# A two-layer decoder with routed experts: work moved between the stages around both expert layers

## The chip, the cores and the metric

The kernel runs on one core of a Trainium2 chip, in float32. The metric is the device time of one launch in microseconds, the median of three runs.

## The reference

Two decoder layers; each is self attention, cross attention and a layer of routed experts, each on a layer norm of x with a residual add. There are 16 x 256 = 4096 tokens of 256 numbers. The change touches only the two expert layers. The first has 8 experts, two per token (256 -> 1024 -> 256 with gelu). The second has 64 experts, one per token:

```python
logits = xt @ gate_w.T + gate_b
sel = jnp.argmax(softmax(logits), axis=-1)
order = jnp.argsort(sel)
ys = jax.lax.ragged_dot(xt[order], expert_w, bincount(sel))   # 64 experts of 256 x 256
ys = ys + expert_b[sel[order]]
out = zeros.at[order].set(ys)                                 # added to x
```

## The kernel before

An expert layer is a row of stages, each closed by a barrier: routing (`route`: logits per token, then counts and slots of every token), sending (each token's row is normalised and scattered by GpSimd's indirect DMA to its slot in `sorted_tokens`), tiles (products of the sorted rows with the experts' weights), and combining (the results are gathered by indirect DMA and added to x, which stays in SBUF).
In the first experts, TensorE transposes the up weights beside the routing and the down weights beside the sending; both are stored in DRAM as `up_rows` and `down_rows`, from where the tile stage loads them by expert.
In the second experts all 64 weights lie in SBUF. A tile of 128 rows has four segments of 32 rows, each with its own expert, whose weights VectorE (two segments), ScalarE (one) and GpSimd (one) copy into a ring of three `w_now` buffers. The expert's number is read from a table into a register of the copying engine first.
The second experts' combining also turns the one-hot choice of each tile of tokens, multiplies it with the biases and adds the product to x.

Of the kernel before, what the change touches and what calls it, by code (L numbers as in the profile page):

```python
# [2288 lines left out]
def route(nc, sh, name, experts, top_k, tiles, gate_w, gate_b, slots, weights, table, chosen, beside=None, beside_out=None, load=None, granule=P):  # L2289
# [6 lines left out]
    with ExitStack() as ctx:  # L2296
# [42 lines left out]
        with nc.Block() as block:  # L2339
# [21 lines left out]
            def _(pe):  # L2361
# [39 lines left out]
                over_pairs(pe, pair) if beside else staged(pe, step)  # L2401
# [16 lines left out]
            @block.scalar  # L2418
            def _(act):
                def turned(b, p):  # L2420
                    act.wait_ge(s_tp, b + 1)
                    act.copy(xT[:, p].rearrange("p k s -> p (k s)"), t_ps[p][:]).then_inc(s_t, 1)

                def pair(n):
                    turned(2 * n, 0)
                    turned(2 * n + 1, 1)
                    beside.take(act, n, beside_out)

                def step(b, p, a, m, z):
                    if a:  # L2430
                        turned(b + 2, p)

                over_pairs(act, pair) if beside else staged(act, step)
                if K > 1:
                    act.wait_ge(s_neg, 1)
                    act.activation(expo[:], expo[:], ACT.Exp).then_inc(s_act, 1)
                    act.activation(weights[:].rearrange("p k t -> p (k t)"), weights[:].rearrange("p k t -> p (k t)"),
                                   ACT.Exp).then_inc(s_act, 1)

            @block.vector  # L2440
            def _(dve):
# [29 lines left out]
                if beside:  # L2471
                    normalise(0, 0)
                    normalise(1, 1)
                    over_pairs(dve, pair)
                else:
                    staged(dve, step)
# [74 lines left out]
def over_pairs(engine, pair):  # L2551

    pair(0)
    with engine.Fori(1, BATCH // 2 - 1) as n:
        pair(n)
    pair(BATCH // 2 - 1)

class TurnedWeights:
# [3 lines left out]
    FILLS = 4  # L2563

# [4 lines left out]
    def allocate(self, ps, sem):  # L2569
        self.bank = [ps(f"{self.name}_ps{n}", [P, 512]) for n in range(self.banks)]  # L2570
        self.loaded = [sem(f"{self.name}_loaded{half}") for half in range(2)]
        self.filled, self.drained = sem(f"{self.name}_in_psum"), sem(f"{self.name}_turned")

    def load(self, sp):
        for half in range(2):
            sp.dma_start(*self.half_of(0, half)).then_inc(self.loaded[half], 16)
        with sp.Fori(1, self.experts) as e:
            for half in range(2):
                sp.wait_ge(self.filled, self.FILLS * e + 2 * half - 2)
                sp.dma_start(*self.half_of(e, half)).then_inc(self.loaded[half], 16)  # L2580

    def turn(self, pe, e):
        for n in range(self.FILLS):
            if n % 2 == 0:
                pe.wait_ge(self.loaded[n // 2], 16 * (e + 1))
            if n >= self.banks or not (isinstance(e, int) and e == 0):
                pe.wait_ge(self.drained, self.FILLS * e + n + 1 - self.banks)
            for c in range(4):
                last = pe.transpose(self.bank[n % self.banks][:, c * P:(c + 1) * P], self.block(n, c), self.sh.ident[:])
# [3 lines left out]
class TurnedUp(TurnedWeights):  # L2593

    def half_of(self, e, half):
        chunks = self.w.shape[1] // P
        w = self.w.rearrange("e (c p) d -> p (e c) d", p=P)
        return (self.nat[:, half * chunks // 2:(half + 1) * chunks // 2, :],
                w[:, bass.ds(e * chunks + half * (chunks // 2), chunks // 2), :])  # L2600

    def block(self, n, c):
        return self.nat[:, n // 2 * 4 + c, n % 2 * P:(n % 2 + 1) * P]

    def take(self, act, e, upT):
        for n in range(self.FILLS):
            act.wait_ge(self.filled, self.FILLS * e + n + 1)
            act.copy(upT[:, bass.ds(e, 1), n % 2, n // 2 * 512:(n // 2 + 1) * 512].rearrange("p a d -> p (a d)"),
                     self.bank[n % self.banks][:]).then_inc(self.drained, 1)

class TurnedDown(TurnedWeights):

    def half_of(self, e, half):
# [3 lines left out]
        return self.nat[:, :, cols], w[:, bass.ds(e * chunks, chunks), cols]  # L2619

    def block(self, n, c):
        return self.nat[:, c % 2, (2 * n + c // 2) * P:(2 * n + c // 2 + 1) * P]
# [44 lines left out]
def l0_experts(nc, sh, outer, scratch, rows_of, gate_w, expert_bias, w_up, w_down):  # L2667
# [9 lines left out]
    with ExitStack() as ctx:  # L2677
        sb, ps, sem = alloc(nc, ctx, "e0w")
        upT = sb("upT", [P, E, KC, I])
        downT = sb("downT", [P, E, IC, DIM])  # L2680
        with ExitStack() as prep:
            sb, ps, sem = alloc(nc, prep, "e0p")
            up_nat = sb("up_nat", [P, IC, DIM])
            route(nc, sh, "e0r", E, K, NP, gate_w, expert_bias, slots, weights, table, None,
                  TurnedUp(sh, "up", w_up, up_nat, 2), upT, granule=GROUP)
        with ExitStack() as send:
            sb, ps, sem = alloc(nc, send, "e0s")
            xs = sb("xs", [P, BUFFERS, DIM])
            down_nat = sb("down_nat", [P, KC, I])
            down = TurnedDown(sh, "down", w_down, down_nat, 4)  # L2690
            down.allocate(ps, sem)
            s_rows = sem("rows_written")
            vector, pool = dispatch_programs(nc, sh, sem, K, slots, xs, scratch.tokens, 0)
            per = TILES // E
            with nc.Block() as block:
# [362 lines left out]
def l1_experts(nc, sh, scratch, gate_w, gate_b, expert_w, expert_b, result, sent, gathered):  # L3058
# [8 lines left out]
    with ExitStack() as outer:  # L3067
# [5 lines left out]
        s_ew = sem("experts_loaded")  # L3073

        with ExitStack() as ctx:
# [4 lines left out]
            def load_experts(sp):  # L3080

                per = E // LOADS
                for e in range(0, E, per):
                    sp.dma_start(ew[:, e:e + per].rearrange("p e k d -> p (e k) d"),
                                 expert_w[e:e + per].rearrange("e (k p) d -> p (e k) d", p=P)).then_inc(s_ew, 16)
                sp.dma_start(eb[:], expert_b).then_inc(s_ew, 16)

            route(nc, sh, "e1r", E, K, NT * PER, gate_w, gate_b, slots, None, table, chosen, load=load_experts, granule=SEG)
            with ExitStack() as send:
                sb, ps, sem = alloc(nc, send, "e1s")  # L3090
                xs = sb("xs", [P, BUFFERS, DIM])
                vector, pool = dispatch_programs(nc, sh, sem, K, slots, xs, scratch.tokens, sent)
                with nc.Block() as block:
                    block.gpsimd(pool)
                    block.vector(vector)

                    @block.sync
                    def _(sp):
                        sp.wait_ge(s_ew, 16 * (LOADS + 1))
# [13 lines left out]
            def pick(engine, i, n, g):  # L3113

                e = engine.value_load(table[0:1, bass.ds(i * PER + g, 1)], min_val=0, max_val=E - 1)
                return w_now[:, n % RING, g].rearrange("p k d -> p (k d)"), ew[:, bass.ds(e, 1)].rearrange("p a k d -> p (a k d)")
# [10 lines left out]
            with nc.Block() as block:  # L3127
# [43 lines left out]
                def _(act):  # L3171
# [4 lines left out]
                    def picked(i, n):  # L3176
                        wait_past(act, s_yp, i - RING + 1)
                        act.copy(*pick(act, i, n, 2)).then_inc(s_picked_act, 1)

                    def tile(i, n, turn):  # L3180
                        if not (isinstance(i, int) and i == NT - 1):
                            turned(i + 1, (n + 1) % D)
                            picked(i + 1, (n + 1) % D)
# [3 lines left out]
                    turned(0, 0)  # L3187
                    picked(0, 0)
# [5 lines left out]
                def _(pool):  # L3194
                    def tile(i, n, turn):
                        wait_past(pool, s_yp, i - RING + 1)
                        pool.tensor_copy(*pick(pool, i, n, 3)).then_inc(s_picked_pool, 1)
# [4 lines left out]
                def _(dve):  # L3202
                    def picked(i, n):
                        wait_past(dve, s_yp, i - RING + 1)
                        for g in range(2):
                            last = dve.tensor_copy(*pick(dve, i, n, g))
                        last.then_inc(s_picked_dve, 1)

                    picked(0, 0)

                    def tile(i, n, turn):
                        if not (isinstance(i, int) and i == NT - 1):
                            picked(i + 1, (n + 1) % D)
                        dve.wait_ge(s_yp, i + 1)
                        wait_past(dve, s_st[n % RING], 16 * (D // RING * turn + n // RING))
                        dve.tensor_copy(y[:, n % RING, :], y_ps[n % 2][:, 0:DIM]).then_inc(s_y, 1)

                    over_tiles(dve, tile)

        with ExitStack() as ctx:  # L3220
            sb, ps, sem = alloc(nc, ctx, "e1c")
            y = sb("y", [P, GATHERS, DIM])
            pickT = sb("pickT", [E, 2, P])
            c_ps = [ps(f"c_ps{n}", [P, 512]) for n in range(2)]
            b_ps = [ps(f"b_ps{n}", [P, 512]) for n in range(2)]
            s_got = sh.got
            s_cp, s_c, s_bp, s_sum, s_out = sem("choice_in_psum"), sem("choice_turned"), sem("bias_in_psum"), sem("summed"), sem("stored")
            s_y = sem("result_added")
            dst = result.rearrange("b (t p) d -> p (b t) d", p=P)
            GROUP = 4  # L3230
            with nc.Block() as block:

                @block.gpsimd
                def _(pool):
                    for t in range(TILES):
                        n = t % GATHERS
                        if t >= GATHERS:
                            pool.wait_ge(s_y, t - GATHERS + 1)
# [3 lines left out]
                @block.tensor  # L3242
                def _(pe):
                    for t in range(TILES):
                        if t >= 2:
                            pe.wait_ge(s_c, t - 1)
                        pe.transpose(c_ps[t % 2][0:E, 0:P], chosen[:, t, :], sh.ident[:]).then_inc(s_cp, 1)  # L3247
                        if t >= 2:
                            pe.wait_ge(s_sum, t - 1)
                        pe.wait_ge(s_c, t + 1)  # L3250
                        pe.matmul(b_ps[t % 2][:, 0:DIM], pickT[:, t % 2, :], eb[:], start=True, stop=True).then_inc(s_bp, 1)  # L3251

                @block.scalar
                def _(act):
                    for t in range(TILES):
                        act.wait_ge(s_cp, t + 1)
                        act.copy(pickT[:, t % 2, :], c_ps[t % 2][0:E, 0:P]).then_inc(s_c, 1)  # L3257
# [96 lines left out]
```

## Time and profile before

| | |
|---|---|
| median of 3 runs | 3250.57 us (3248.42 to 3251.58) |
| profiled execution, its time | 3236.67 us |
| profiled execution, its span | 3235.0 us |
| TensorE busy | 81% |
| VectorE busy | 64% |
| ScalarE busy | 44% |
| GpSimd busy | 24% |
| mean granted TensorE clock | 0.888 |

### The profile page before, as it was taken

The numbers are of one execution on the slowest core, as the hardware profiler recorded it, in microseconds if no ns is written. First come the engines' busy times: TensorE is split into PE (matmuls) and PEld (weight loads), VectorE is DVE, ScalarE is ACT, GpSimd is POOL, SyncE is SP. The second block draws the span as 40 slices with busy tenths as digits, with TensorE's granted clock in tenths as the row PEclk, the third lists the DMA queues.
The fourth block names the chain that finished last, engine by engine and source line by source line (L and its number), as shares of the span: only waits on it lengthen the run. The fifth ranks groups of instructions, "written<-read, shape, count | busy, mean of one in ns | idle before, by whom it ended". The sixth has DMA issues, their size and how long they took to land. (4 is left out here: it accounts for less than half of the span.)

```text
span 3235.0 us, 59341 instructions
## 1 busy us (share of the span) xinstructions
PE 2605.1 (81%) x19764; PEld 2168.4 (67%) x19764; DVE 2084.5 (64%) x4411; ACT 1432.6 (44%) x3352; POOL 772.6 (24%) x714
## 2 busy tenths in 40 slices
PE   5978799999743999998079999999996889976177
PEld 4866588888632999997067777777775756645032
DVE  5853689889433777775756666666665567753564
ACT  2520243343310777775444545545453466751041
POOL 0000354454115000001723323333232001110434
PEclk8987899999755999999589999999998989985595
DMA  7000000000248655664300000000002732216143
GB/s 276 0 2 0 1 1 0 0 0 0 65 190 294 266 214 215 223 223 149 104 1 1 1 0 0 0 0 0 0 0 65 229 93 88 89 32 208 68 128 117
DMA packets 165268, 270.56 MB, mean 84 GB/s; under 512 B 21088, under 2 KB 140592, under 8 KB 151856
## 3 DMA queue, kind: packets, MB, share of 16 engines
q1 hardware_dynamic: 144096, 219.84, 20.0%
q0 software_dynamic: 9216, 25.18, 2.4%
q10 hardware_dynamic: 11856, 24.26, 2.0%
q8 instruction: 56, 0.92, 0.1%
q14 instruction: 44, 0.36, 0.0%
HBM read 191.85 MB, written 77.37 MB: 83 GB/s over the span
## 5 line engine op out<-in xcount | busy, mean ns | idle before, releaser
L1558 ACT ACTIVATE a_prob<-a_s_ps,a_ntop 128x256 f32<-128x256 f32 x512 | 235.6, 472 | 356.2 <-DVE a_ntop L1632 356.2
L1607 POOL TENSOR_TENSOR a_prob<-a_prob,a_rden 128x1024 f32<-128x1024 f32 x128 | 242.4, 1894 | 574.4 <-DVE a_rden L1637 574.4
L2173 ACT ACTIVATE x1a_prob<-x1a_st_ps,x1a_mask_now 128x512 f32<-128x512 f32 x256 | 162.4, 687 | 89.5 <-PE x1a_st_ps L2104 87.3
L2227 DVE TENSOR_REDUCE x1a_top<-x1a_s_ps 128x4 f32<-128x1024 f32 x128 | 155.9, 1222 | 71.1 <-PE x1a_s_ps L2088 69.3
L1632 DVE TENSOR_REDUCE a_ntop<-a_s_ps 128x4 f32<-128x1024 f32 x128 | 156.3, 1221 | 68.3 <-PE a_s_ps L1483 68.3
L1145 ACT ACTIVATE x0b_sq<-x0b_f 128x1024 f32<-128x1024 f32 x64 | 67.9, 1060 | 282.0 <-DVE x0b_f L1219 281.9
L2973 POOL DMA_INDIRECT e0c_ya<-sorted_results,e_slots x64 | 68.9, 1076 | 508.6 <-POOLq L2776 489.4
L68 PE MATMUL e0x_up_ps<-e0x_xT_high,e0x_up_w_high 128*128 128x256 f32 x624 | 180.5, 289 | 1.7 <-DVE e0x_up_w_low L2904 1.7
L68 PE MATMUL e0x_up_ps<-e0x_xT_high,e0x_up_w_low 128*128 128x256 f32 x624 | 177.5, 285 | 0.0
L68 PE MATMUL e0x_up_ps<-e0x_xT_low,e0x_up_w_high 128*128 128x256 f32 x624 | 177.4, 284 | 0.0
L68 PE MATMUL e0x_y_ps<-e0x_down_w_high,e0x_hT_high 128*128 128x256 f32 x624 | 176.6, 283 | 0.0
L68 PE MATMUL e0x_y_ps<-e0x_down_w_low,e0x_hT_high 128*128 128x256 f32 x624 | 176.6, 283 | 0.0
L68 PE MATMUL e0x_y_ps<-e0x_down_w_high,e0x_hT_low 128*128 128x256 f32 x624 | 176.6, 283 | 0.0
L1644 DVE COPY a_pT<-a_pT_ps 128x512 f32<-128x512 f32 x256 | 160.9, 670 | 0.7 <-PE a_pT_ps L1492 0.7
L1648 DVE TENSOR_TENSOR a_outT_low<-a_o_ps,a_outT_high 128x256 fp32r<-128x256 f32 x128 | 54.1, 423 | 148.6 <-ACT a_outT_high L1582 148.6
L1503 PE MATMUL a_o_ps<-a_pT,a_v 128*64 128x256 f32 x1024 | 142.7, 401 | 1.2 <-DVE a_outT_low L1648 1.2
L1492 PE MATMUL a_pT_ps<-ident,a_prob 128*128 128x128 f32 x1024 | 140.9, 281 | 0.0
L1658 DVE SCALAR_TENSOR_TENSOR a_kqT_low<-a_fill,a1w_kq_bias,a_kqT_high 128x256 fp32r<-128x256 f32 x256 | 109.3, 478 | 44.4 <-ACT a_kqT_high L1571 44.3
L2918 DVE TENSOR_TENSOR e0x_hT_low<-e0x_h,e0x_hT_high 128x512 fp32r<-128x512 f32 x156 | 104.4, 688 | 37.6 <-ACT e0x_hT_high L2884 37.6
L1492 PEld LDWEIGHTS a_pT_ps<-ident,a_prob 128*128 128x128 f32 x1024 | 110.4, 141 | 18.4 <-issue 1.9
L68 PEld LDWEIGHTS e0x_up_ps<-e0x_xT_high,e0x_up_w_high 128*128 128x128 f32 x624 | 120.6, 193 | 2.1 <-issue 2.1
L2866 ACT CAST e0x_xT_high<-e0x_t_ps 128x512 fp32r<-128x512 f32 x39 | 22.9, 587 | 223.8 <-PE e0x_t_ps L2827 223.8
(571 smaller groups left out, 8620.5 us busy)
## 6 DMA issues: line engine op xcount, KB each, us to landing
e0x_up_raw<-up_rows SPq DMA_DIRECT2D x39, 1024.0 KB, 4.8
e0x_down_raw<-down_rows SPq DMA_DIRECT2D x39, 1024.0 KB, 5.4
x_qk<-head_rows SPq DMA_DIRECT2D x384, 64.0 KB
head_rows<-x1p_rows_out SPq DMA_DIRECT2D x32, 512.0 KB, 3.8
e1w_ew<-in_L_ffn_expert_w_dram SPq DMA_DIRECT2D x8, 2048.0 KB, 18.0
sorted_tokens<-zeros SPq DMA_DIRECT2D x10, 1024.0 KB, 12.4
e0x_xg<-sorted_tokens SPq DMA_DIRECT2D x39, 256.0 KB, 2.8
sorted_results<-e0x_y SPq DMA_DIRECT2D x39, 256.0 KB, 2.2
```

The source lines that it names most:

```text
L68: last = pe.matmul(out, a[x], b[y], start=at == 0, stop=at == n - 1)
L1492: last = pe.transpose(pT_ps[n][:, j, t * P:(t + 1) * P], prob[:, h % RING, n, t, j * P:(j + 1) * P], sh.ident[:])
L1503: last = pe.matmul(o_ps[h % 2][DH * n:DH * (n + 1), 0:SEQ], v[:, j, at:at + DH], pT[:, h % 2, n, j, :], start=j == 0, stop=j == TPB - 1)
L1558: last = act.activation(prob[:, h % RING, n, t, :], s_ps[:, n, t * SEQ:(t + 1) * SEQ], ACT.Exp, bias=ntop[:, h % RING, n, t:t + 1], accum_ ...
L1607: last = pool.tensor_tensor(p, p, scale_of, ALU.mult)
L1632: dve.tensor_reduce(ntop[:, h % RING], s_ps[:].rearrange("p n (t s) -> p n t s", t=TPB), AXIS.X, ALU.max, negate=True).then_inc(s_top, 1)
L1644: dve.tensor_copy(pT[:, h % 2, n], pT_ps[n][:]).then_inc(s_pT, 1)
L1658: last = dve.scalar_tensor_tensor(kqT[1][:, number, side, :], bank[:, side * SEQ:(side + 1) * SEQ], kq_bias[:, side, number:number + 1], k ...
L2173: last = act.activation(prob[:, c % 2, j, 2 * (h % 2):2 * (h % 2) + 2, :], st_ps[:, :, j * SEQ:(j + 1) * SEQ], ACT.Exp, bias=mask_now[:, p ...
L2227: dve.tensor_reduce(dst, s_ps[h % 2][:].rearrange("p n (t s) -> p n t s", t=TPB), AXIS.X, ALU.max).then_inc(s_max, 1)
L2918: dve.tensor_tensor(part[1], h[:, n, :], part[0], ALU.subtract).then_inc(s_hl, 1)
L2973: pool.indirect_dma_start(ya[:, n, j, :], None, scratch.results[0:rows_used, :], bass.IndirectOffsetOnAxis(ap=slots[:, j, t:t + 1], axis=0 ...
```

## The change

Second experts, tiles: each engine reads the registers of a tile before it waits; per tile VectorE copies two and one segments in turn (two tiles ahead instead of one), ScalarE one, GpSimd one and two. Second experts, sending: the bias products and their adds to x run there, in VectorE's case two tiles of tokens late; the bias table is loaded first and has its own semaphore. The combining keeps the gathers, one add per tile, and the stores. First experts, routing: the loop over pairs of batches is written out, VectorE normalises the next pair before it takes the logits of this one, the natural weights have two buffers (`COPIES = 2`, up and down), and ScalarE issues the store of each expert's up rows right after turning it; the sending no longer does.

```diff
 def route(...)
-                over_pairs(pe, pair) if beside else staged(pe, step)
+                if beside:
+                    for n in range(PAIRS):
+                        pair(n)
+                else:
+                    staged(pe, step)
...
                     turned(2 * n + 1, 1)
                     beside.take(act, n, beside_out)
+                    beside.store(act, n, beside_out, *beside_rows)
...
                 def pair(n):
+                    if n < PAIRS - 1:
+                        normalise(2 * n + 2, 0)
+                        normalise(2 * n + 3, 1)
                     take(2 * n, 0)
                     take(2 * n + 1, 1)
-                    if not (isinstance(n, int) and n == PAIRS - 1):
-                        normalise(2 * n + 2, 0)
-                        normalise(2 * n + 3, 1)
...
 class TurnedWeights:
     FILLS = 4
+    COPIES = 2
...
     def load(self, sp):
-        for half in range(2):
-            sp.dma_start(*self.half_of(0, half)).then_inc(self.loaded[half], 16)
-        with sp.Fori(1, self.experts) as e:
+        for e in range(self.experts):
             for half in range(2):
-                sp.wait_ge(self.filled, self.FILLS * e + 2 * half - 2)
-                sp.dma_start(*self.half_of(e, half)).then_inc(self.loaded[half], 16)
+                if e >= self.COPIES:
+                    sp.wait_ge(self.filled, self.FILLS * (e - self.COPIES) + 2 * half + 2)
+                sp.dma_start(*self.half_of(e, half)).then_inc(self.loaded[e % self.COPIES][half], 16)
...
+    def store(self, act, e, upT, rows_of_up, s_rows):
+        act.wait_ge(self.drained, self.FILLS * (e + 1))
+        act.dma_start(rows_of_up[e * P:(e + 1) * P, :], upT[:, e].rearrange("p k i -> p (k i)")).then_inc(s_rows, 16)
...
 def l0_experts(...)
-                    for e in range(E):
-                        act.dma_start(rows_of.up[e * P:(e + 1) * P, :], upT[:, e].rearrange("p k i -> p (k i)")).then_inc(s_rows, 16)
...
 def l1_experts(...)
 # sending
+                    @block.tensor
+                    def _(pe):
+                        pe.wait_ge(s_eb, 16)
...
+                        choice(0)
+                        for t in range(TILES):
+                            if t + 1 < TILES:
+                                choice(t + 1)
+                            pe.wait_ge(s_c, t + 1)
+                            if t >= 2:
+                                pe.wait_ge(s_biased, t - 1)
+                            pe.matmul(b_ps[t % 2][:, 0:DIM], pickT[:, t % 2, :], eb[:], start=True, stop=True).then_inc(s_bp, 1)
...
+                        def add(t):
+                            dve.wait_ge(s_bp, t + 1)
+                            dve.tensor_tensor(sh.x[:, t, :], sh.x[:, t, :], b_ps[t % 2][:, 0:DIM], ALU.add).then_inc(s_biased, 1)
+
+                        vector(dve, lambda t: add(t - LATE) if t >= LATE else None)
+                        for t in range(TILES - LATE, TILES):
+                            add(t)
 # tiles
+            SHARES = dict(dve=((0, 1), (0,)), act=((2,), (1,)), pool=((3,), (2, 3)))
+
+            def copies(engine, who, i, n):
+
+                segments = SHARES[who][n % 2]
+                experts = [engine.value_load(table[0:1, bass.ds(i * PER + g, 1)], min_val=0, max_val=E - 1) for g in segments]
+                return [(w_now[:, n % RING, g].rearrange("p k d -> p (k d)"), ew[:, bass.ds(e, 1)].rearrange("p a k d -> p (a k d)"))
+                        for g, e in zip(segments, experts)]
...
                     def tile(i, n, turn):
-                        if not (isinstance(i, int) and i == NT - 1):
-                            picked(i + 1, (n + 1) % D)
+                        ahead = not (isinstance(i, int) and i >= NT - 2)
+                        pairs = copies(dve, "dve", i + 2, (n + 2) % D) if ahead else None
                         dve.wait_ge(s_yp, i + 1)
                         wait_past(dve, s_st[n % RING], 16 * (D // RING * turn + n // RING))
                         dve.tensor_copy(y[:, n % RING, :], y_ps[n % 2][:, 0:DIM]).then_inc(s_y, 1)
+                        if ahead:
+                            picked(pairs)
 # combining
                         dve.wait_ge(s_got[n], gathered + 16 * (t // GATHERS + 1))
-                        dve.tensor_tensor(sh.x[:, t, :], sh.x[:, t, :], y[:, n, :], ALU.add).then_inc(s_y, 1)
-                        dve.wait_ge(s_y, t + 1)
-                        dve.wait_ge(s_bp, t + 1)
-                        dve.tensor_tensor(sh.x[:, t, :], sh.x[:, t, :], b_ps[t % 2][:, 0:DIM], ALU.add).then_inc(s_sum, 1)
+                        dve.tensor_tensor(sh.x[:, t, :], sh.x[:, t, :], y[:, n, :], ALU.add).then_inc(s_sum, 1)
```

## Rows read from the trace of the kernel before

**Rows 1.** Groups of instructions, 2880 to 3235 us; busy us, mean ns | idle before, releaser.
```profile
L3158 PE MATMUL e1x_y_ps<-e1x_w_now,e1x_xgT 128*32 128x256 f32 x768 | 54.6, 403 | 24.8 <-DVE e1x_w_now L3206 7.0 <-ACT e1x_w_now L3178 6.6 <-DVE e1x_y L3216 5.3
L3206 DVE COPY e1x_w_now<-e1w_ew 128x512 f32 x96 | 51.5, 539 | 34.8 <-issue 33.2
...
L3216 DVE COPY e1x_y<-e1x_y_ps 128x256 f32<-128x256 f32 x48 | 20.1, 419 | 5.1 <-PE e1x_y_ps L3158 4.9
```

**Rows 2.** Stretches of 20 us: length, busy us of PE, PEld, DVE, ACT, POOL; clock, DMA, GB/s.
```profile
880.00:900.00 20.00, 17.28 (x96) 15.61 (x96) 3.48 (x13) 9.02 (x16) 0.00 (x0) 0.67 0.35 111
...
940.00:960.00 20.00, 3.94 (x16) 3.14 (x16) 4.95 (x12) 0.00 (x0) 8.38 (x9) 0.50 0.96 390
...
3175.00:3195.00 20.00, 15.59 (x32) 6.27 (x30) 8.07 (x21) 2.59 (x10) 15.42 (x16) 0.50 0.59 177
```

**Rows 3.** Timeline, end of the first sending: start, duration, instruction [idle before it].
```profile
1034.27 0.96 POOL L2651 DMA_INDIRECT sorted_tokens<-e0s_xs,e_slots  x1 [0.30 <-issue]
1043.28 0.38 SPq L2781 DMA_DIRECT2D e0x_xg<-sorted_tokens  x1
```

More of the change, by code:

```diff
@@ L2286, in doubling_sum, with route @@
     return a
-def route(nc, sh, name, experts, top_k, tiles, gate_w, gate_b, slots, weights, table, chosen, beside=None, beside_out=None, load=None, granule=P):
+def route(nc, sh, name, experts, top_k, tiles, gate_w, gate_b, slots, weights, table, chosen, beside=None, beside_out=None, beside_rows=None, load=None, granule=P):
     E, K = experts, top_k
@@ L2431, in step @@
                         turned(b + 2, p)
-                over_pairs(act, pair) if beside else staged(act, step)
+                if beside:
+                    for n in range(PAIRS):
+                        pair(n)
+                else:
+                    staged(act, step)
                 if K > 1:
@@ L2473, in _ @@
                     normalise(1, 1)
-                    over_pairs(dve, pair)
+                    for n in range(PAIRS):
+                        pair(n)
                 else:
@@ L2548 @@
 WHOLE = float(1 << 23)
[L2551 to L2556, printed above, removed]
 class TurnedWeights:
     FILLS = 4
+    COPIES = 2
     def __init__(self, sh, name, w, nat, banks):
@@ L2570, in allocate @@
         self.bank = [ps(f"{self.name}_ps{n}", [P, 512]) for n in range(self.banks)]
-        self.loaded = [sem(f"{self.name}_loaded{half}") for half in range(2)]
+        self.loaded = [[sem(f"{self.name}{copy}_loaded{half}") for half in range(2)] for copy in range(self.COPIES)]
         self.filled, self.drained = sem(f"{self.name}_in_psum"), sem(f"{self.name}_turned")
     def load(self, sp):
-        for half in range(2):
-            sp.dma_start(*self.half_of(0, half)).then_inc(self.loaded[half], 16)
-        with sp.Fori(1, self.experts) as e:
+        for e in range(self.experts):
             for half in range(2):
-                sp.wait_ge(self.filled, self.FILLS * e + 2 * half - 2)
-                sp.dma_start(*self.half_of(e, half)).then_inc(self.loaded[half], 16)
+                if e >= self.COPIES:
+                    sp.wait_ge(self.filled, self.FILLS * (e - self.COPIES) + 2 * half + 2)
+                sp.dma_start(*self.half_of(e, half)).then_inc(self.loaded[e % self.COPIES][half], 16)
     def turn(self, pe, e):
@@ L2584, in turn @@
             if n % 2 == 0:
-                pe.wait_ge(self.loaded[n // 2], 16 * (e + 1))
-            if n >= self.banks or not (isinstance(e, int) and e == 0):
+                pe.wait_ge(self.loaded[e % self.COPIES][n // 2], 16 * (e // self.COPIES + 1))
+            if n >= self.banks or e > 0:
                 pe.wait_ge(self.drained, self.FILLS * e + n + 1 - self.banks)
             for c in range(4):
-                last = pe.transpose(self.bank[n % self.banks][:, c * P:(c + 1) * P], self.block(n, c), self.sh.ident[:])
+                last = pe.transpose(self.bank[n % self.banks][:, c * P:(c + 1) * P], self.block(e, n, c), self.sh.ident[:])
             last.then_inc(self.filled, 1)
@@ L2598, in half_of, with block @@
         w = self.w.rearrange("e (c p) d -> p (e c) d", p=P)
[L2599 to L2603, printed above, removed]
+        return (self.nat[:, e % self.COPIES, half * chunks // 2:(half + 1) * chunks // 2, :],
+                w[:, e * chunks + half * (chunks // 2):e * chunks + (half + 1) * (chunks // 2), :])
+    def block(self, e, n, c):
+        return self.nat[:, e % self.COPIES, n // 2 * 4 + c, n % 2 * P:(n % 2 + 1) * P]
     def take(self, act, e, upT):
@@ L2607, in take @@
             act.wait_ge(self.filled, self.FILLS * e + n + 1)
-            act.copy(upT[:, bass.ds(e, 1), n % 2, n // 2 * 512:(n // 2 + 1) * 512].rearrange("p a d -> p (a d)"),
-                     self.bank[n % self.banks][:]).then_inc(self.drained, 1)
+            act.copy(upT[:, e, n % 2, n // 2 * 512:(n // 2 + 1) * 512], self.bank[n % self.banks][:]).then_inc(self.drained, 1)
+    def store(self, act, e, upT, rows_of_up, s_rows):
+        act.wait_ge(self.drained, self.FILLS * (e + 1))
+        act.dma_start(rows_of_up[e * P:(e + 1) * P, :], upT[:, e].rearrange("p k i -> p (k i)")).then_inc(s_rows, 16)
 class TurnedDown(TurnedWeights):
@@ L2618, in half_of, with block @@
         cols = slice(half * cols, (half + 1) * cols)
-        return self.nat[:, :, cols], w[:, bass.ds(e * chunks, chunks), cols]
-    def block(self, n, c):
-        return self.nat[:, c % 2, (2 * n + c // 2) * P:(2 * n + c // 2 + 1) * P]
+        return self.nat[:, e % self.COPIES, :, cols], w[:, e * chunks:(e + 1) * chunks, cols]
+    def block(self, e, n, c):
+        return self.nat[:, e % self.COPIES, c % 2, (2 * n + c // 2) * P:(2 * n + c // 2 + 1) * P]
     def take(self, dve, e, downT):
@@ L2680, in l0_experts @@
         downT = sb("downT", [P, E, IC, DIM])
+        s_rows = sem("rows_written")
         with ExitStack() as prep:
             sb, ps, sem = alloc(nc, prep, "e0p")
-            up_nat = sb("up_nat", [P, IC, DIM])
+            up_nat = sb("up_nat", [P, TurnedUp.COPIES, IC, DIM])
             route(nc, sh, "e0r", E, K, NP, gate_w, expert_bias, slots, weights, table, None,
-                  TurnedUp(sh, "up", w_up, up_nat, 2), upT, granule=GROUP)
+                  TurnedUp(sh, "up", w_up, up_nat, 2), upT, (rows_of.up, s_rows), granule=GROUP)
         with ExitStack() as send:
@@ L2688, in l0_experts @@
             xs = sb("xs", [P, BUFFERS, DIM])
-            down_nat = sb("down_nat", [P, KC, I])
+            down_nat = sb("down_nat", [P, TurnedDown.COPIES, KC, I])
             down = TurnedDown(sh, "down", w_down, down_nat, 4)
             down.allocate(ps, sem)
-            s_rows = sem("rows_written")
             vector, pool = dispatch_programs(nc, sh, sem, K, slots, xs, scratch.tokens, 0)
@@ L3072, in l1_experts @@
         eb = sb("eb", [E, DIM])
-        s_ew = sem("experts_loaded")
+        s_ew, s_eb = sem("experts_loaded"), sem("expert_biases_loaded")
         with ExitStack() as ctx:
@@ L3082, in load_experts @@
                 per = E // LOADS
+                sp.dma_start(eb[:], expert_b).then_inc(s_eb, 16)
                 for e in range(0, E, per):
@@ L3085, in load_experts @@
                                  expert_w[e:e + per].rearrange("e (k p) d -> p (e k) d", p=P)).then_inc(s_ew, 16)
-                sp.dma_start(eb[:], expert_b).then_inc(s_ew, 16)
             route(nc, sh, "e1r", E, K, NT * PER, gate_w, gate_b, slots, None, table, chosen, load=load_experts, granule=SEG)
@@ L3091, in l1_experts @@
                 xs = sb("xs", [P, BUFFERS, DIM])
+                pickT = sb("pickT", [E, 2, P])
+                c_ps = [ps(f"c_ps{n}", [P, 512]) for n in range(2)]
+                b_ps = [ps(f"b_ps{n}", [P, 512]) for n in range(2)]
+                s_cp, s_c, s_bp, s_biased = sem("choice_in_psum"), sem("choice_turned"), sem("bias_in_psum"), sem("bias_added")
                 vector, pool = dispatch_programs(nc, sh, sem, K, slots, xs, scratch.tokens, sent)
+                LATE = 2
                 with nc.Block() as block:
@@ L3094, in l1_experts, with choice @@
                     block.gpsimd(pool)
-                    block.vector(vector)
                     @block.sync
                     def _(sp):
-                        sp.wait_ge(s_ew, 16 * (LOADS + 1))
+                        sp.wait_ge(s_ew, 16 * LOADS)
+                    @block.tensor
+                    def _(pe):
+                        pe.wait_ge(s_eb, 16)
+                        def choice(t):
+                            if t >= 2:
+                                pe.wait_ge(s_c, t - 1)
+                            pe.transpose(c_ps[t % 2][0:E, 0:P], chosen[:, t, :], sh.ident[:]).then_inc(s_cp, 1)
+                        choice(0)
[3 more added lines that the diff above has]
+                            pe.wait_ge(s_c, t + 1)
+                            if t >= 2:
+                                pe.wait_ge(s_biased, t - 1)
+                            pe.matmul(b_ps[t % 2][:, 0:DIM], pickT[:, t % 2, :], eb[:], start=True, stop=True).then_inc(s_bp, 1)
@@ new lines, in _ @@
+                    @block.scalar
+                    def _(act):
+                        for t in range(TILES):
+                            act.wait_ge(s_cp, t + 1)
+                            if t >= 2:
+                                act.wait_ge(s_bp, t - 1)
+                            act.copy(pickT[:, t % 2, :], c_ps[t % 2][0:E, 0:P]).then_inc(s_c, 1)
+                    @block.vector
+                    def _(dve):
+                        def add(t):
[4 more added lines that the diff above has]
+                            add(t)
@@ L3174, in turned, with turned_and_picked @@
                         act.copy(xgT[:, n % 2].rearrange("p k s -> p (k s)"), t_ps[n % 2][:, 0:KC * P]).then_inc(s_t, 1)
-                    def picked(i, n):
+                    def turned_and_picked(i, n):
+                        pairs = copies(act, "act", i, n)
+                        turned(i, n)
                         wait_past(act, s_yp, i - RING + 1)
-                        act.copy(*pick(act, i, n, 2)).then_inc(s_picked_act, 1)
+                        for pair in pairs:
+                            last = act.copy(*pair)
+                        last.then_inc(s_picked_act, 1)
                     def tile(i, n, turn):
                         if not (isinstance(i, int) and i == NT - 1):
-                            turned(i + 1, (n + 1) % D)
-                            picked(i + 1, (n + 1) % D)
+                            turned_and_picked(i + 1, (n + 1) % D)
                         act.wait_ge(s_y, i + 1)
                         act.dma_start(scratch.results[bass.ds(i * P, P), :], y[:, n % RING, :]).then_inc(s_st[n % RING], 16)
-                    turned(0, 0)
-                    picked(0, 0)
+                    turned_and_picked(0, 0)
                     over_tiles(act, tile)
@@ L3195, in tile @@
                     def tile(i, n, turn):
+                        pairs = copies(pool, "pool", i, n)
                         wait_past(pool, s_yp, i - RING + 1)
-                        pool.tensor_copy(*pick(pool, i, n, 3)).then_inc(s_picked_pool, 1)
+                        for pair in pairs:
+                            last = pool.tensor_copy(*pair)
+                        last.then_inc(s_picked_pool, 1)
                     over_tiles(pool, tile)
@@ L3202, in _, with picked @@
                 def _(dve):
[L3203 to L3206, printed above, removed]
+                    def picked(pairs):
+                        for pair in pairs:
+                            last = dve.tensor_copy(*pair)
                         last.then_inc(s_picked_dve, 1)
-                    picked(0, 0)
+                    for i in range(2):
+                        picked(copies(dve, "dve", i, i))
                     def tile(i, n, turn):
-                        if not (isinstance(i, int) and i == NT - 1):
-                            picked(i + 1, (n + 1) % D)
+                        ahead = not (isinstance(i, int) and i >= NT - 2)
+                        pairs = copies(dve, "dve", i + 2, (n + 2) % D) if ahead else None
                         dve.wait_ge(s_yp, i + 1)
@@ L3222, in l1_experts @@
             y = sb("y", [P, GATHERS, DIM])
-            pickT = sb("pickT", [E, 2, P])
-            c_ps = [ps(f"c_ps{n}", [P, 512]) for n in range(2)]
-            b_ps = [ps(f"b_ps{n}", [P, 512]) for n in range(2)]
             s_got = sh.got
-            s_cp, s_c, s_bp, s_sum, s_out = sem("choice_in_psum"), sem("choice_turned"), sem("bias_in_psum"), sem("summed"), sem("stored")
-            s_y = sem("result_added")
+            s_sum, s_out = sem("summed"), sem("stored")
             dst = result.rearrange("b (t p) d -> p (b t) d", p=P)
@@ L3237, in _ @@
                         if t >= GATHERS:
-                            pool.wait_ge(s_y, t - GATHERS + 1)
+                            pool.wait_ge(s_sum, t - GATHERS + 1)
                         pool.indirect_dma_start(y[:, n, :], None, scratch.results[0:NT * P, :],
                                                 bass.IndirectOffsetOnAxis(ap=slots[:, 0, t:t + 1], axis=0)).then_inc(s_got[n], 16)
[L3242 to L3257, printed above, removed]
                 @block.vector
```

3 lines of the change are left out of this document (removed).

## The prediction

> Four stages are touched, and each has its own limit. In the second experts' tile loop VectorE does two weight copies of 539 ns and one of 419 ns per tile, and the two registers it reads for them cost it 33.2 us of issue time over 48 tiles, 0.69 us per tile [rows 1]: 2.19 us per tile, while TensorE's products are 54.6 us in all, 1.14 us per tile. The change leaves VectorE one and a half copies and reads registers ahead of waits. By my estimate VectorE then needs 1.75 us, and the round from product to y, to ScalarE's copies, to the product two tiles on allows about 1.85 us. That is 0.33 us x 48 = 16 us less.
>
> The last stage runs at the pace of the bias products: TensorE did 32 instructions, 10.7 token tiles, in 20 us at half clock, 1.88 us per tile, 60 us in all [rows 2]. Without them the gathers' pace remains, 1.26 us as one indirect transfer takes with its gap [rows 3], 40 us and a tail: 17 us less. The bias work goes into the sending of tokens, whose 32 transfers take 40 us. TensorE's 15.6 busy us over 10.7 tiles are 1.46 us per tile at half clock, 47 us and a start: 9 us more.
>
> In the first experts' sending GpSimd's 64 transfers begin near 949 us (9 of them before 960) [rows 2] and the last at 1034.3 us, 6 us over their bare pace, and the next stage's first load follows 9 us later [rows 3]. With 8 MB of stores gone I expect 8 us less.
>
> In the first routing TensorE was busy 17.3 of 20 us at a clock of 0.67, DMA engines 0.35 [rows 2]. Two buffers and early normalisation should close part of the gaps: 8 us less; the moved stores find idle DMA engines.
>
> Sum: 16 + 17 - 9 + 8 + 8 = 40 us less, 3211 us, between 3196 and 3231.
>
> It ends slower if the stores and the unrolled code stretch the routing by 20 us, the bias work at half clock stretches the sending by 20 us and the tile loop stays bound by the same round of waits, for 3260 us. Chances: faster 0.93, within 0.2% 0.04, slower 0.03.

## The result, and the profile after

The changed kernel takes 3196.99 us (median of 4 runs, 3196.4 to 3201.05), the kernel before 3249.49 us in the runs beside it: a ratio of 0.9849, 95% interval 0.9836 to 0.9863, or 45 to 53 us less. The traced executions differ by less, 3235.0 and 3195.7 us of span, because the traced one of before was 13 us under the median of its kernel.

The trace is cut into stages by the first instruction of each. These are the tile views of the changed kernel: instruction and tile, count, ns min/median/max, first and last start in us, shape.

```profile
L2372 PE MATMUL e0r_t_ps<-ident,e0r_xn x64: 272/273/445, 856.8 to 896.4; 128*128 128x128 f32 x64
...
L2656 POOL DMA_INDIRECT sorted_tokens<-e0s_xs,e_slots x64: 957/963/1332, 922.3 to 1012.3; - x64
...
L2830 PE MATMUL e0x_t_ps<-ident,e0x_xg x156: 271/272/474, 1023.3 to 1469.4; 128*128 128x128 f32 x156
...
L2372 PE MATMUL e1r_t_ps<-ident,e1r_xn x64: 421/421/446, 2893.4 to 2946.6; 128*128 128x128 f32 x64
...
L2656 POOL DMA_INDIRECT sorted_tokens<-e1s_xs,e_slots x32: 957/962/1077, 2997.7 to 3042.0; - x32
...
L3194 PE MATMUL e1x_t_ps<-ident,e1x_xg x96: 272/327/477, 3049.6 to 3143.2; 128*128 128x128 f32 x96
...
L3289 POOL DMA_INDIRECT e1c_y<-sorted_results,e_slots x32: 945/949/1002, 3150.0 to 3189.0; - x32
```

The same starts in the trace of before are 855.5, 940.7, 1045.9, 2915.3, 3019.9, 3066.9 and 3168.5 us. The differences give the stages, in us, here with those of the six experiments of the next section (1: old order of VectorE put back; 2: new order alone; 3: bias move alone; 4: ScalarE's register read moved; 5: stores put back; 6: one up buffer):

| stage | before | after | 1 | 2 | 3 | 4 | 5 | 6 |
|---|---|---|---|---|---|---|---|---|
| first routing | 85.2 | 65.5 | 82.1 | 75.0 | 83.6 | 66.4 | 65.0 | 87.6 |
| first sending | 105.2 | 101.0 | 99.8 | 110.6 | 109.7 | 101.5 | 110.2 | 100.1 |
| first tiles to second routing | 1869.4 | 1870.1 | 1871.4 | 1872.0 | 1875.2 | 1871.0 | 1870.4 | 1871.1 |
| second routing | 104.6 | 104.3 | 104.5 | 105.8 | 104.6 | 104.1 | 104.1 | 104.3 |
| second sending | 47.0 | 51.9 | 51.9 | 47.0 | 51.9 | 52.0 | 52.8 | 53.3 |
| second tiles | 101.6 | 100.4 | 100.5 | 101.0 | 98.8 | 86.2 | 99.9 | 100.8 |
| second combining | 66.5 | 45.7 | 45.7 | 70.4 | 45.7 | 45.8 | 45.6 | 45.7 |

Two stages carry the gain, the first routing (19.7 us) and the second combining (20.8 us, of which the second sending takes back 4.9). The first sending gives 4.2 us between these two traces, and the tile loop 1.2 us.

Where [rows 2] had a clock of 0.67 in the routing, the stretches of the changed kernel read so (busy us, then clock, DMA share, GB/s):

```profile
860.00:880.00 20.00, 18.14 (x156) 16.73 (x155) 6.61 (x24) 12.41 (x24) 0.00 (x0) 0.99 0.97 347
880.00:900.00 20.00, 18.42 (x147) 17.22 (x147) 4.36 (x16) 11.93 (x23) 0.00 (x0) 0.91 0.94 353
...
3015.00:3035.00 20.00, 20.00 (x42) 8.27 (x40) 10.50 (x29) 3.43 (x14) 13.00 (x14) 0.50 0.26 92
...
3155.00:3175.00 20.00, 0.00 (x0) 0.00 (x0) 6.54 (x16) 0.00 (x0) 15.18 (x16) 0.50 0.66 198
```

In the routing TensorE now runs at 0.99 and 0.91 of full clock, with the DMA engines 0.97 and 0.94 busy. In the second sending it is busy all the time, at half clock (1.2 GHz). In the combining it has nothing left to do, and the 20 us hold 16 gathers, as [rows 2] already had with TensorE beside them: the gathers had been ahead (the last one of before started at 3214.4 us), and the bias products came last (the last one started at 3230.5 us).

One pair of batches in the routing, in the timeline of before (start, duration, instruction, idle before it):

```profile
879.51 1.76 PE L2372 MATMUL e0r_t_ps<-ident,e0r_xn 128*128 128x128 f32 x8 [1.32 <-DVE e0r_xn L2449]
...
881.07 3.33 PE L2589 MATMUL e0r_up_ps<-ident,e0p_up_nat 128*128 128x128 f32 x16
...
884.24 1.85 PE L2381 MATMUL e0r_l_ps<-e0r_gwT,e0r_xT 128*128 128x8 f32 x16
...
887.41 1.97 PE L2372 MATMUL e0r_t_ps<-ident,e0r_xn 128*128 128x128 f32 x8 [1.32 <-DVE e0r_xn L2449]
```

and in the changed kernel:

```profile
873.27 1.07 PE L2372 MATMUL e0r_t_ps<-ident,e0r_xn 128*128 128x128 f32 x8
...
875.65 1.06 PE L2591 MATMUL e0r_up_ps<-ident,e0p_up_nat 128*128 128x128 f32 x8 [0.44 <-ACT e0w_upT L2610]
...
876.55 1.85 PE L2381 MATMUL e0r_l_ps<-e0r_gwT,e0r_xT 128*128 128x8 f32 x16
...
878.26 1.07 PE L2372 MATMUL e0r_t_ps<-ident,e0r_xn 128*128 128x128 f32 x8
```

A pair took 7.90 us (879.51 to 887.41) and takes 4.99 us. The gap that VectorE left is 1.32 us of the 2.91. Most of the rest is clock: the same eight transposes last 1.76 to 1.97 us at the old pace and 1.07 us at the new. The sixteen gate products (`e0r_l_ps`) last 1.85 us in both.

### The profile page after: what moved, and what is told of

It reads as the page before. It is cut to its first block and busy times, and to the rows that moved or that the text cites. A ratio compares the mean times of both kernels' runs of the same rounds, so it can differ in the third digit from the quotient of the medians.

```text
span 3195.7 us, 59052 instructions
## 1 busy us (share of the span) xinstructions
PE 2584.6 (81%) x19764; PEld 2154.2 (67%) x19764; DVE 2077.5 (65%) x4387; ACT 1427.4 (45%) x3352; POOL 786.4 (25%) x738
```

## The experiments

Each ran beside the kernel before, so its ratio is to that kernel (0.9849 for the changed kernel). The stages are those of the table.

**1. VectorE's old order put back.** In the changed kernel:

```diff
                 def pair(n):
-                    if n < PAIRS - 1:
-                        normalise(2 * n + 2, 0)
-                        normalise(2 * n + 3, 1)
                     take(2 * n, 0)
                     take(2 * n + 1, 1)
+                    if n < PAIRS - 1:
+                        normalise(2 * n + 2, 0)
+                        normalise(2 * n + 3, 1)
```

> The changed kernel, with VectorE's old order in the first routing alone put back: it takes the logits of a pair of batches before it normalises the next pair. Two weight buffers, the written-out loop and the stores inside the routing stay. Theory A (TensorE's density): the gap of 1.3 us per pair before the token transposes comes back, TensorE falls back to half clock, and a pair takes near 8 us again: the routing is 15 to 20 us longer than in the changed kernel (first transpose to first token sent 80 to 85 us instead of 65.5), the whole 0.5% slower than the changed kernel. Theory B (the weight buffers and the written-out loop made the gain): only the bare gap returns, 8 x 1.3 us, so the routing is at most 10 us longer and the granted clock stays above 0.9.

Measured 3210.65 us, ratio 0.988 (0.9862 to 0.9898). The routing took 82.1 us, 16.6 of the 19.7 us back, with 0.76 of full clock. Its stretch, and one pair's start in its timeline:

```profile
876.00:896.00 20.00, 17.27 (x108) 15.73 (x107) 4.91 (x18) 8.23 (x15) 0.00 (x0) 0.76 0.82 271
```

```profile
887.42 1.76 PE L2372 MATMUL e0r_t_ps<-ident,e0r_xn 128*128 128x128 f32 x8 [0.91 <-DVE e0r_xn L2458]
```

The bare gap, 0.91 us in each of seven pairs, is 6.4 us; 16.6 were lost. So theory A holds: with a gap of under 1 us in every pair the clock stays low, and that costs more than the gaps by themselves. The total says less, 14 us, than the stage.

**2. The new order alone, in the kernel before.**

```diff
                 def pair(n):
-                    take(2 * n, 0)
-                    take(2 * n + 1, 1)
                     if not (isinstance(n, int) and n == PAIRS - 1):
                         normalise(2 * n + 2, 0)
                         normalise(2 * n + 3, 1)
+                    take(2 * n, 0)
+                    take(2 * n + 1, 1)
```

> The kernel before, with VectorE's new order in the first routing alone: it normalises the next pair of batches before it takes the logits of this one. One weight buffer, the loop and the stores in the sending stay. Theory A: with the 1.3 us gap gone TensorE is dense, the granted clock rises from about 0.7 to above 0.9, and the routing shortens by nearly all of the 19.7 us that it shortened in the changed kernel: 14 to 20 us, 3232 us or so. Theory B: a single buffer cannot feed a 5 us pair (1 MB per pair, half of it waiting for the last transposes that read the buffer), so TensorE waits for loads instead of for VectorE, the clock stays low, and 0 to 8 us are gained.

Measured 3233.49 us, ratio 0.9962 (0.9945 to 0.9979); the routing 75.0 us, 10.2 less than before. Neither theory had it. The whole trace does not show this gain: the first sending took 110.6 us and the second combining 70.4, where the trace of before had 105.2 and 66.5, and the span is 2.9 us longer, though the median is 15 us lower. In the routing the clock rises and falls again, and the waits of this stage name what came in place of VectorE (waiting engine and instruction, what it waited for, us in all, times, longest). The stretches and two waits of this kernel, and the wait of before:

```profile
856.00:876.00 20.00, 17.83 (x125) 16.34 (x126) 5.91 (x20) 9.95 (x18) 0.00 (x0) 0.84 0.55 169
876.00:896.00 20.00, 18.77 (x121) 17.64 (x120) 5.27 (x18) 10.15 (x18) 0.00 (x0) 0.72 0.48 142
```

```profile
PE e0r_up_ps L2589 <- DMA e0p_up_nat<-in_L_ffn_w_up_dram: 4.4, 5, 1.5
...
PE e0r_t_ps L2372 <- DVE e0r_xn L2449: 1.0, 1, 1.0
```

```profile
PE e0r_t_ps L2372 <- DVE e0r_xn L2449: 9.9, 8, 1.3
```

VectorE's wait is down from 9.9 us to 1.0, and five waits for the natural weights, up to 1.5 us each, have appeared. With one buffer the load did not keep up with the shorter pairs. This led to experiment 6.

**3. The bias move alone, in the kernel before.** The second experts' sending and combining are those of the changed kernel, the tile loop and the whole of the first experts those of before.

```diff
 # sending: tensor, scalar and vector programs of the bias products as in the changed kernel
+                vector(dve, lambda t: add(t - LATE) if t >= LATE else None)
 # combining: one add per tile, no bias products
-                        dve.tensor_tensor(sh.x[:, t, :], sh.x[:, t, :], b_ps[t % 2][:, 0:DIM], ALU.add).then_inc(s_sum, 1)
```

> The kernel before, with the bias products moved from the second experts' combining into their sending, and nothing else. Theory A (two stages with limits of their own): the combining falls to the pace of the gathers, 1.26 us per tile of tokens, 66.5 to about 46 us, and the sending becomes TensorE-bound and 5 us longer: 16 us less, 3235 us or so. Rival: the combining's gain came from the tile loop before it or from the engines' state, and the bias move alone gives below 8 us.

Measured 3223.59 us, ratio 0.9913 (0.989 to 0.9936). The combining fell from 66.5 to 45.7 us and the sending rose from 47.0 to 51.9, both to the tenth as in the changed kernel: 15.9 us net, so the gain of the combining does not come from the loop ahead of it. Its stretches (sending, then combining):

```profile
3055.00:3075.00 20.00, 20.00 (x42) 8.60 (x41) 9.36 (x25) 3.37 (x13) 12.51 (x13) 0.50 0.26 92
...
3180.00:3200.00 20.00, 0.00 (x0) 0.00 (x0) 5.78 (x14) 0.00 (x0) 15.12 (x17) 0.50 0.58 172
```

13 transfers per 20 us with TensorE full at half clock, where the sending of before had 16 in 20 us. The median moved by 25 us, more than the 15.9 us of these two stages; the others of this kernel's trace together took 6 us more than in the trace of before, so the rest is not explained by the change.

**4. ScalarE's register read ahead of its wait for y**, in the changed kernel:

```diff
                     def tile(i, n, turn):
-                        if not (isinstance(i, int) and i == NT - 1):
-                            turned_and_picked(i + 1, (n + 1) % D)
-                        act.wait_ge(s_y, i + 1)
-                        act.dma_start(scratch.results[bass.ds(i * P, P), :], y[:, n % RING, :]).then_inc(s_st[n % RING], 16)
+                        last_tile = isinstance(i, int) and i == NT - 1
+                        pairs = copies(act, "act", i + 1, (n + 1) % D) if not last_tile else None
+                        if not (isinstance(i, int) and i == 0):
+                            act.wait_ge(s_y, i)
+                            act.dma_start(scratch.results[bass.ds((i - 1) * P, P), :], y[:, (n - 1) % RING, :]).then_inc(s_st[(n - 1) % RING], 16)
+                        if not last_tile:
+                            turned_and_picked(i + 1, (n + 1) % D, pairs)
```

> The changed kernel, with ScalarE in the second experts' tile loop reading the expert's number before it waits for y of the tile before, instead of after it; order of stores and copies unchanged. Theory A: the loop's period of 1.98 us is set by a round over two tiles, product 1.07, y copy 0.42, issue of the store 0.35, register read about 0.75, copy of the turned tokens 0.37, weight copy 0.62; the read leaves the round, which becomes 3.2 us or 1.6 us per tile, where TensorE's own 1.51 us and its gaps are near: 8 to 17 us less than the changed kernel. Theory B: the loop is bound by TensorE with its gaps and by VectorE and GpSimd, whose copies slow each other (VectorE's went from 539 to 659 ns): less than 3 us changes.

Measured 3184.94 us, ratio 0.9808 (0.979 to 0.9826), 12 us less than the changed kernel; the tile loop fell from 100.4 to 86.2 us. The timeline of the changed kernel, one round, which spans two tiles:

```profile
3090.09 1.07 PE L3205 MATMUL e1x_y_ps<-e1x_w_now,e1x_xgT 128*32 128x256 f32 x16 [1.25 <-ACT e1x_w_now L3228]
...
3091.22 0.42 DVE L3268 COPY e1x_y<-e1x_y_ps 128x256 f32<-128x256 f32 x1 [0.77 <-PE e1x_y_ps L3205]
...
3091.82 0.34 ACTq L3235 DMA_DIRECT2D sorted_results<-e1x_y  x1
...
3092.89 0.37 ACT L3221 COPY e1x_xgT<-e1x_t_ps 128x256 f32<-128x256 f32 x1 [1.10 <-issue]
...
3093.16 0.62 ACT L3228 COPY e1x_w_now<-e1w_ew 128x512 f32 x1
...
3093.88 1.07 PE L3205 MATMUL e1x_y_ps<-e1x_w_now,e1x_xgT 128*32 128x256 f32 x16 [0.55 <-ACT e1x_w_now L3228]
```

and that of this kernel:

```profile
3075.32 0.42 DVE L3272 COPY e1x_y<-e1x_y_ps 128x256 f32<-128x256 f32 x1 [1.08 <-PE e1x_y_ps L3205]
...
3075.91 0.34 ACTq L3235 DMA_DIRECT2D sorted_results<-e1x_y  x1
3076.36 0.37 ACT L3221 COPY e1x_xgT<-e1x_t_ps 128x256 f32<-128x256 f32 x1 [0.88 <-DVE e1x_y L3272]
...
3076.63 0.62 ACT L3227 COPY e1x_w_now<-e1w_ew 128x512 f32 x1
```

From the end of the store's issue (3091.82 + 0.34) to ScalarE's next copy (3092.89) there were 0.73 us, in which it read the register; here there are 0.11 us (3075.91 + 0.34 to 3076.36). In the groups of the two kernels TensorE's idle time before its products falls from 25.7 to 11.7 us:

```profile
L3205 PE MATMUL e1x_y_ps<-e1x_w_now,e1x_xgT 128*32 128x256 f32 x768 | 53.0, 393 | 25.7 <-ACT e1x_w_now L3228 22.9 <-DVE e1x_w_now L3257 1.5 <-DVE e1x_y L3268 1.0
```

```profile
L3205 PE MATMUL e1x_y_ps<-e1x_w_now,e1x_xgT 128*32 128x256 f32 x768 | 52.8, 392 | 11.7 <-ACT e1x_w_now L3227 4.5 <-DVE e1x_y L3272 3.8 <-POOL e1x_w_now L3252 1.8
```

Theory A holds: the round through ScalarE, from a product over y, the store and the register read to the product two tiles on, set the changed loop's pace.

**5. The stores put back into the first sending**, in the changed kernel:

```diff
                     beside.take(act, n, beside_out)
-                    beside.store(act, n, beside_out, *beside_rows)
...
+                    for e in range(E):
+                        act.dma_start(rows_of.up[e * P:(e + 1) * P, :], upT[:, e].rearrange("p k i -> p (k i)")).then_inc(s_rows, 16)
```

> The changed kernel, with the eight stores of the up rows put back from the first routing into the first sending. If taking the 8 MB out of the sending is worth what the traces hint at (start of sending to the next stage's first transposes: 101.0, 99.8 and 101.5 us with the stores gone, 105.2, 110.6 and 109.7 us with them), the sending grows by 5 to 9 us, the routing stays near 65 us or gets up to 2 us shorter, and the whole is 3 to 9 us slower than the changed kernel. Rival: the sending is bound by GpSimd's 64 transfers at 1.26 us and by the down weights, and the stores only move the wait: less than 2 us.

Measured 3203.49 us, ratio 0.9858 (0.9842 to 0.9874), 6.5 us more than the changed kernel by the medians, though the two intervals overlap. The sending took 110.2 us, 9.2 more, the routing 65.0. TensorE's wait for the down weights stands in its waits with 38.1 us, against 10.5 us in three waits in the changed kernel:

```profile
PE e0s_down_ps L2590 <- DMA e0s_down_nat<-in_L_ffn_w_down_dram: 38.1, 6, 13.2
```

The four traced kernels with the stores in the sending have 105.2 to 110.6 us there, the four without 99.8 to 101.5; the means differ by 8.3 us. Three of the four with the stores also have a single buffer for the down weights, and they are no longer (105.2, 110.6, 109.7) than the one with two (110.2), so this buffer shows no gain of its own. The trace of before, with its 105.2, thus understates what moving the stores gave.

**6. One buffer for the natural up weights**, in the changed kernel:

```diff
 class TurnedUp(TurnedWeights):
+    COPIES = 1
```

> The changed kernel, with one buffer instead of two for the natural up weights; early normalisation, written-out loop and stores inside the routing stay. Theory A2 (formed on the run in which early normalisation alone gave 10.2 of the 19.7 us: the early order closes VectorE's gap and the second buffer closes the load gap of 1.2 to 1.5 us that then opens, and only with both gone does the clock stay at full): the routing is 73 to 80 us instead of 65.5, and the granted clock in it is 0.7 to 0.85, so the whole is 8 to 14 us slower than the changed kernel. Rival: the written-out loop makes the rest of the gain, and one buffer costs less than 3 us.

Measured 3218.95 us, ratio 0.992 (0.9895 to 0.9945), 22 us more than the changed kernel. The routing took 87.6 us, longer than the 85.2 of before and well beyond what was expected. Its waits, and the longest gap's end in its timeline:

```profile
PE e0r_up_ps L2591 <- DMA e0p_up_nat<-in_L_ffn_w_up_dram: 11.9, 6, 4.1
```

```profile
885.02 1.97 PE L2591 MATMUL e0r_up_ps<-ident,e0p_up_nat 128*128 128x128 f32 x8 [4.07 <-DMA e0p_up_nat<-in_L_ffn_w_up_dram]
886.78 3.42 PE L2381 MATMUL e0r_l_ps<-e0r_gwT,e0r_xT 128*128 128x8 f32 x16
```

After a wait of 4.07 us the sixteen gate products take 3.42 us, where dense they take 1.85. So the second buffer is needed, and the written-out loop does not make the gain without it. Beyond the lost buffer, the loads here share the DMA engines with the stores, which they did not in experiment 2: there the waits for loads were 4.4 us in all and at most 1.5 us, and a load landed in 4.1 us (median), here in 4.9 us. One buffer beside the stores and one without them were not compared with all else equal.

## Why the prediction was right on the whole and wrong in its parts

The forecast was 40 us less, 3211 us, between 3196 and 3231, and 3197 us came, at the lower edge. The time fell inside the range partly by luck: a gain of the clock in the first routing, which had no term, stood in for a gain of the second tile loop, which did not come. The kernel became faster by 45 to 53 us mainly because two stages shrank: the last one, from which the bias products were taken, and the routing of the first experts, in which TensorE runs dense and near full clock. With the bias products moved alone in the kernel before, the last stage fell from 66.5 to 45.7 us while the sending grew from 47.0 to 51.9 us, 15.9 us net. The routing fell from 85.2 to 65.5 us, and with either VectorE's old order or a single weight buffer put back it took 82.1 or 87.6 us.

**The last stage: right, a little small.** It was said to run at the pace of the bias products, 1.88 us per tile of tokens, and to fall to that of the gathers, 1.26 us, 17 us less. It fell by 20.8. The old pace was 1.98 us, as the chain of work that ended last before shows; the 1.88 came from counting the products in one stretch of 20 us, and the 60 us left out the 3 us around the products:

```profile
3174.49 1.19 PE e1c_b_ps L3251 x2
3176.47 1.19 PE e1c_b_ps L3251 x2
```

The same chain in the changed kernel shows the new pace:

```profile
3151.35 0.96 POOL e1c_y L3289
3152.31 0.30 issue
3152.61 0.95 POOL e1c_y L3289
...
3187.70 3.53 DMA e1c_y<-sorted_results,e_slots
```

Nearly every gather is 0.95 us with 0.30 us to the next, 1.25 us in all; behind the last come its landing, 3.5 us, one add and the last store.

**The second sending: right in kind, 9 us expected, 4.9 measured.** From the pace of the bias products in the last stage, 1.46 us of TensorE per tile, a TensorE-bound stage was forecast. It came so: the 32 transfers start over 44.3 us (2997.7 to 3042.0), 1.43 us apart, against 39.3 us before. The 9 us were 47 us of products against 40 us of transfers and 2 us for a start-up; the pace cost 5.0 us, and the start-up did not appear.

**The first sending: 8 us expected for taking the 8 MB of stores out; sized right, from a misread start.** The two traces show 4.2 us, but with the stores put back into the changed kernel the stage took 110.2 us instead of 101.0, and over four traces with and four without them the difference is 8.3 us. The forecast took the transfers to begin near 949 us and so to run 6 us over their bare pace of 1.26 us. They began at 940.7 us and ran 14 us over it, so there was more to gain than the forecast had found.

**The first routing: 8 us expected, 19.7 measured; the mis-sized term.** The step that failed is that closing part of the gaps was priced, and the return of TensorE's clock was not. TensorE's waits for VectorE's normalised rows, at most 1.3 us each, were 9.9 us in all before. The other half is TensorE's clock: it was granted 0.67 to 0.74 of full, between its two levels of 1.2 and 2.4 GHz, in a stage in which it was busy 16 to 17 of 20 us, and 0.91 to 0.99 once these waits were gone; eight transposes fell from up to 1.97 to 1.07 us. With VectorE's old order alone put back into the changed kernel, gaps of 0.91 us, 6.4 us in all, came back, the clock fell to 0.67 to 0.76 and the stage was 16.6 us longer. The Trainium skill, "TensorE: Matmul & The Clock Gate", section "What's actually happening", puts it as "the default state is throttled, and activity releases the throttle"; these traces agree as far as that the routing ran near full clock once it was dense. The clock cannot be read off the busy share, though: the second sending was at half clock with TensorE marked busy 20.00 of 20 us, and the second tile loop of the changed kernel at 0.99 to 1.00 with 13.8 to 15.3 of 20 us. Why these two differ stays open.

Both the order and the second buffer are needed. VectorE's new order alone in the kernel before brought only 10.2 us, since waits of up to 1.5 us for the weight loads took the old gap's place. The order with one buffer for the up weights, and the stores beside it, was worse than before at 87.6 us, with waits of up to 4.1 us. All but the order, that is the buffers, the stores and the written-out loop, brought 3.1 us. The written-out loop was not tried by itself.

**The second tile loop: 16 us expected, 1.2 measured; this step was wrong.** It was said that VectorE bound the loop at 2.19 us per tile, and that with a share of its copies gone the round through ScalarE would allow 1.85. VectorE was indeed full before: in its steady loop, read over 80 us or some 40 tiles, it hardly waited for anything but its own issue, 22.3 us, and it went from copy to copy:

```profile
DVE e1x_w_now L3206 <- issue: 22.3, 58, 0.7
```

```profile
3099.94 1.27 DVE L3206 COPY e1x_w_now<-e1w_ew 128x512 f32 x2 [0.21 <-issue]
3101.12 0.42 DVE L3216 COPY e1x_y<-e1x_y_ps 128x256 f32<-128x256 f32 x1
3101.97 1.27 DVE L3206 COPY e1x_w_now<-e1w_ew 128x512 f32 x2 [0.43 <-issue]
```

But a tile took it 1.98 us and not 2.19: the sum of the forecast added means of copies whose records overlap (the y copy starts at 3101.12, the weight copies end at 3101.21) and 0.69 us of reads where this loop shows 0.56. So 0.2 of the 0.33 us to be gained per tile were never there. In the changed kernel VectorE idles 35.7 us waiting for products, so it no longer bounds the loop, but the round through ScalarE was mis-sized as well: it was put at 1.85 us per tile and is also 1.98: the product 1.07, the y copy 0.42, the store's issue 0.34, a register read in 0.73 us, the turned tokens' copy 0.37 and the weight copy 0.62, with gaps between, over two tiles. The forecast had the registers read ahead of waits. ScalarE's read does stand ahead of a wait, but behind the one that matters, that for y. With ScalarE's read moved ahead of that wait as well, the loop took 86.2 us instead of 100.4 and the kernel 3184.9 instead of 3197.0 us. So a gain of the expected size, 15.4 us against the loop of before, was there, held back by one register read.

The errors had opposite signs: 15 us too much for the loop, 12 too little for the routing, 4 too little for each of the two bias terms. The five changed stages sum to 41.0 us in the two traces, whose spans differ by 39.3; with the first sending taken from eight traces that is 43 to 45 us. The medians differ by 52.5. Of the 7 to 9 us between, the last stage may hold some, as its old form took 66.5 us in the trace of before and 70.4 in another trace with the bias products unmoved; the rest stays open.

## What to carry to other kernels

Where TensorE is busy most of the time, short waits recur and its granted clock is low, price the waits by what the stage would take at full clock, and look for the wait that comes next: here the new order alone gave 10.2 us, the buffers without it at most 3.1, and both together 19.7. Before relieving the engine that bounds a loop, add up the longest round through the others, register reads included; where two limits have the same length, moving one gives nothing. A read "ahead of a wait" helps only ahead of the wait that ends last.

## What the runs showed of the hardware

- A register read from a table in SBUF took ScalarE 0.73 us in the round (the end of a DMA issue to its next copy), and 0.11 us were left there once it stood elsewhere. On VectorE the idle time ahead of its two weight copies per tile, with a register read for each, was 22.3 us over 40 tiles, 0.56 us per tile.
- VectorE's weight copies slowed when GpSimd copied more. These are the tile views of before and after, the latter from 3060 us on:

```profile
L3206 DVE COPY e1x_w_now<-e1w_ew x96: 417/428/841, 3065.9 to 3163.2; 128x512 f32 x96
```

```profile
L3257 DVE COPY e1x_w_now<-e1w_ew x64: 410/683/858, 3059.5 to 3143.5; 128x512 f32 x64
L3248 POOL COPY e1x_w_now<-e1w_ew x62: 616/617/810, 3060.8 to 3141.4; 128x512 f32 x62
```

  The median rose from 428 to 683 ns while GpSimd's stayed near 617, and over the whole stage 24 copies fewer (96 to 72) saved VectorE only 6.0 us of 51.5. The Trainium skill, "SBUF — State Buffer", section "Who interferes with whom", has the two engines share one pair of ports as an exclusive lock in VectorE's two-port copies, the later one waiting. The medians agree with a wait behind the other's copy; that the lock is the cause was not tested by itself.
- Eight megabytes of stores beside the first sending cost 8.3 us there (means of four traces each); beside the routing no cost was seen (65.0 us without them, 65.5 with), with the DMA engines up to 0.97 busy, with two buffers for the weights.
